# Two-tile layer norms and two-array expert scatters in a two-layer model on one Trainium2 core

## The chip, the cores and the metric

The program runs on one core of one Trainium2 chip. Its time is the device time of one execution in microseconds (us), of which three runs were made. The engines are TensorE (PE in the rows, PEld for its weight loads), VectorE (DVE), ScalarE (ACT), GpSimd (POOL) and SyncE (SP, which here only issues DMAs). DMAs issued by SP go through queue q1, those issued by POOL through queue q0; both are served by the core's 16 DMA engines.

## The reference

A batch of 4 x 1024 tokens of width 256 passes two layers. Each normalises its input and adds an attention-like part and a feed-forward part to it:

```python
x = L0_attn_input_
xn = _layernorm(x, axis=-1)
x = x + _L0_attn_ref(xn, ...) + _L0_ffn_ref(xn, ...)     # chunked state-space scan, ternary-weight feed-forward
xn = _layernorm(x, axis=-1)
x = x + _L1_attn_ref(xn, ...) + _L1_ffn_ref(xn, ...)     # gated delta rule, routed experts
```

The layer norm subtracts the mean over the 256 features and divides by the root of the variance plus 1e-5. The routed part sends each token to 4 of 32 experts, at most 128 tokens to an expert (the tokens past 128 are dropped), multiplies each expert's answer by a weight, and sums the answers on the token's row:

```python
xe = jnp.zeros((E, CAP, D), flat.dtype).at[e_flat, pos].set(flat[tok], mode='drop')
h = relu2(jnp.einsum('ecd,ehd->ech', xe, up_w))
ye = jnp.einsum('ech,edh->ecd', h, down_w)
gathered = jnp.where(valid[:, None], ye[e_flat, jnp.minimum(pos, CAP - 1)], 0.0) * topk_w.reshape(-1)[:, None]
routed = gathered.reshape(T, K, D).sum(axis=1).reshape(B, S, D)
```

A shared expert of width 512 is added for every token.

## The kernel before

The 4096 tokens lie in the free dimension, the 256 features in 2 x 128 partitions (KD = 2); a tile is 512 tokens (TW), so there are 8 tiles (NT). The residual `net_res` stays in SBUF all the time. The stages follow one another, and each ends in a barrier of all engines: load x, layer norm (`ln`), ternary feed-forward (`quant`, `ffn`), scan (`ssm`), layer norm again, delta rule (`kda`, much the longest), routing with the shared expert (`route`), experts (`moe`). No planner orders anything here: every engine runs its own program, written out by hand, in order, and waits on semaphores.

*Layer norm* (lines 111 to 167, called twice). Each engine runs a loop over the 8 tiles. PE sums the features of a tile by a product with a matrix of ones (two matmuls into `mean_ps`, line 132), DVE subtracts the mean (two instructions into `xc`, line 162), ACT squares (two, line 146), PE sums the squares into `var_ps` (line 136), ACT takes Ln (line 149) and Exp (line 152) to get `rstd`, DVE multiplies (two, line 167, into `first_xn`). There is one of each buffer, so only the next tile's mean can run ahead.

*Routing* (from line 2729). SP's program writes the normalised token rows into the DRAM array `table`, zeroes the 128 rows behind the tokens in `table` and in the output (lines 2786 and 2787; unused slots of an expert point there), and then stores the shared expert's rows to the output as they come (line 2790, 32 stores out of two buffers). The number of each expert's token rows comes back as `slots`.

*Experts* (from line 3088). SP loads all expert weights in 16 DMAs. POOL first issues 32 indirect loads (line 3114), one per expert, each fetching 128 rows of 288 floats out of `table` into `moe_xe`. PE, DVE and ACT compute the experts in turn. Then POOL issues 32 indirect stores (line 3120) that add the 128 rows of `moe_y` onto the output rows by DMA:

```python
for e in range(E_N):
    pool.wait_ge(y_set, e + 2)
    if e:
        pool.wait_ge(summed, e * 16)
    pool.indirect_dma_start(out=out, ..., compute_op=ALU.add).then_inc(summed, 16)
```

Two experts may name the same token, so each of these adding scatters waits until the one ahead of it has landed. At the end POOL clears the stage's semaphores.

Of the kernel before, what the change touches and what calls it, by code (L numbers as in the profile page):

```python
# [5 lines left out]
F32 = mybir.dt.float32  # L6
# [104 lines left out]
def layer_norm(nc, name, res, xn, ones):  # L111


    with Scope(nc, name) as s:
        mean_ps, var_ps = s.ps("mean_ps"), s.ps("var_ps")
        xc, sq = s.sb("xc", [P, KD, TW]), s.sb("sq", [P, KD, TW])
        lnv, rstd, eps = s.sb("lnv", [P, TW]), s.sb("rstd", [P, TW]), s.sb("eps", [P, 1])
        mean_ready, centred, squared = s.sem("mean_ready"), s.sem("centred"), s.sem("squared")
        var_ready, rstd_ready, normed, act_step = s.sem("var_ready"), s.sem("rstd_ready"), s.sem("normed"), s.sem("act_step")
        eps_set = s.sem("eps_set")  # L120
        with nc.Block() as block:
# [5 lines left out]
            @block.tensor  # L127
            def _(pe):
                with pe.Fori(0, NT) as i:
                    pe.wait_ge(centred, i * KD + 1)  # L130
                    for k in range(KD):
                        mm = pe.matmul(mean_ps[:], ones[:], res[:, k, ds(i * TW, TW)], start=(k == 0), stop=(k == KD - 1))
                    mm.then_inc(mean_ready, 1)
                    pe.wait_ge(squared, (i + 1) * KD + 1)
                    for k in range(KD):
                        mm = pe.matmul(var_ps[:], ones[:], sq[:, k, :], start=(k == 0), stop=(k == KD - 1))
                    mm.then_inc(var_ready, 1)

            @block.scalar
            def _(act):  # L140
                act.wait_ge(eps_set, 2)
                act.preload_act_table_set("natural_log_exp_and_others")
                with act.Fori(0, NT) as i:
                    for k in range(KD):
                        act.wait_ge(centred, i * KD + k + 2)
                        act.activation(sq[:, k, :], xc[:, k, :], ACT.Square).then_inc(squared, 1)
                    act.wait_ge(var_ready, i + 2)
                    act.wait_ge(rstd_ready, i + 1)
                    act.activation(lnv[:], var_ps[:], ACT.Ln, bias=eps[:, 0:1], scale=1.0 / DM).then_inc(act_step, 1)
                    act.wait_ge(act_step, i + 2)  # L150
# [1242 lines left out]
def delta(nc, res, xd, ones, ident, a):  # L1393
# [20 lines left out]
    with Scope(nc, "kda") as s:  # L1414
# [90 lines left out]
        with nc.Block() as block:  # L1505
# [917 lines left out]
            def _(dve):  # L2423
# [302 lines left out]
                turns(dve, body)  # L2726


def route(nc, res, xn, ident, a, out, table, slots):

# [609 lines left out]
```

## Time and profile before

| | |
|---|---|
| three runs | 6167.98, 6168.15, 6175.29 us; median 6168.15 us |
| profiled execution | 6174.54 us, of which the span from first to last instruction is 6172.8 us |
| granted TensorE clock, mean | 0.914 of full speed |
| first layer norm | 14.1 to 83.4 us of the span |
| second layer norm | 1524.2 to 1591.4 us |
| routing | about 5777 to 5976 us |
| experts | 5980 us to the end |

The profile is one execution. A page of it gives busy time by engine and the chain of work that ended last; the trace behind it answers for any stretch. Times in rows are microseconds from the span's start, means of one instruction are ns. "Idle before" is how long the engine had stood still, and behind it stands what ended that.

### The profile page before, as it was taken

To read this page: it belongs to the slowest core of one execution; us is meant where nothing else is said; L and a number is where in the kernel's file an instruction comes from. 1 tells how busy PE (TensorE), PEld (TensorE's weight loads), DVE (VectorE), ACT (ScalarE), POOL (GpSimd) and SP (SyncE) were. 2 spreads that over 40 slices of the span, in tenths; PEclk is the share of its full clock that TensorE was granted. 3 is DMA by queue.
4 is the path that set the end of the run, shared out by engine and by line. 5 is a ranking of instruction groups with operands and counts; after the bars stand their busy time and mean duration, and the time that the engine had idled before them with its cause. 6 is when DMAs were issued, how large, how long until landed. Compare 5 with 4: busy or idle time off the path is not lost. (4 is left out here: it accounts for less than half of the span.)

```text
span 6172.8 us, 226252 instructions
## 1 busy us (share of the span) xinstructions
PE 5095.3 (83%) x93045; PEld 3164.8 (51%) x93069; DVE 4282.0 (69%) x5477; ACT 3580.2 (58%) x5722; POOL 3455.2 (56%) x2696
## 2 busy tenths in 40 slices
PE   4785888887488999989888889888888998988780
PEld 1332444444155656556555556655555665556560
DVE  5565767665377777778777877877777787877340
ACT  3564555555366666667666666666666666666220
POOL 2346666565365656556665656656665666656143
PEclk6897888888799999999999999999999999999795
DMA  1000000000100000000000000000000000000132
GB/s 48 1 1 12 13 12 14 12 14 6 54 15 13 15 12 15 18 12 15 13 15 12 13 22 12 15 13 15 11 13 22 12 15 12 13 14 7 67 111 30
DMA packets 129822, 116.64 MB, mean 19 GB/s; under 512 B 15216, under 2 KB 122128, under 8 KB 127760
## 3 DMA queue, kind: packets, MB, share of 16 engines
q1 hardware_dynamic: 122640, 92.64, 4.8%
q8 instruction: 804, 13.17, 0.9%
q0 software_dynamic: 6144, 8.92, 0.8%
q14 instruction: 234, 1.92, 0.1%
HBM read 83.92 MB, written 17.60 MB: 16 GB/s over the span
## 5 line engine op out<-in xcount | busy, mean ns | idle before, releaser
L1621 POOL TENSOR_TENSOR kda_kb<-kda_kb,kda_pr 128x512 f32<-128x512 f32 x384 | 478.0, 1245 | 702.1 <-PE kda_bank L1849 482.9
L2568 DVE TENSOR_TENSOR kda_kq<-kda_kq,kda_pr 128x1024 f32<-128x1024 f32 x384 | 655.3, 1707 | 1.7 <-PE kda_bank L1849 0.7
L1633 POOL TENSOR_TENSOR kda_kraw<-kda_kraw,kda_tq 128x1024 f32<-128x1024 f32 x192 | 575.6, 2998 | 54.3 <-ACT kda_tq L2169 54.0
L1627 POOL TENSOR_TENSOR kda_v<-kda_v,kda_tq 128x1024 f32<-128x1024 f32 x192 | 513.7, 2675 | 112.4 <-ACT kda_tq L2154 112.4
L673 POOL TENSOR_TENSOR ssm_wg<-ssm_wg,ssm_gm 128x512 f32<-128x512 f32 x256 | 350.9, 1391 | 305.9 <-ACT ssm_wg L1068 305.6
L1948 PE MATMUL kda_bank<-kda_neg_i,kda_v 128*128 128x128 f32 x1024 | 234.9, 313 | 245.7 <-DVE kda_st L2598 160.3
L2320 ACT ACTIVATE kda_rr<-kda_bank 128x128 f32<-128x128 f32 x512 | 140.7, 275 | 428.9 <-PE kda_bank L1950 427.3
L1948 PEld LDWEIGHTS kda_bank<-kda_neg_i,kda_v 128*128 128x128 f32 x1024 | 178.2, 197 | 408.0 <-issue 305.2
L2586 DVE COPY kda_uu<-kda_bank 128x128 f32<-128x128 f32 x512 | 144.3, 282 | 259.1 <-PE kda_bank L1959 257.5
L1849 PEld LDWEIGHTS kda_bank<-kda_kq,kda_kb 128*32 128x32 f32 x20480 | 214.2, 111 | 173.6 <-issue 153.9
L1819 PE MATMUL kda_bank<-kda_gate,kda_w_o 128*128 128x512 f32 x512 | 296.3, 663 | 4.5 <-DVE kda_gate L2609 3.7
L1849 PE MATMUL kda_bank<-kda_kq,kda_kb 128*32 128x32 f32 x20480 | 247.4, 199 | 50.1 <-DVE kda_la L2550 16.9
L1728 PE MATMUL kda_bank<-kda_xnb,kda_w_v 128*128 (+1 forms) x512 | 282.1, 679 | 2.3 <-DVE kda_kb L2521 2.3
L2489 DVE SCALAR_TENSOR_TENSOR kda_kraw<-kda_raw,kda_tab,kda_kraw 128x1024 f32<-128x1024 f32 x192 | 279.3, 1455 | 2.4
L1959 PEld LDWEIGHTS kda_bank<-kda_rr,kda_inv 128*128 128x128 f32 x1024 | 178.5, 194 | 199.3 <-issue 132.0
L1621 POOL TENSOR_TENSOR kda_kb<-kda_kb,kda_av 128x512 f32<-128x512 f32 x64 | 97.4, 1523 | 306.0 <-PE kda_bank L1849 306.0
L1898 PEld LDWEIGHTS kda_bank<-kda_inv_q,kda_low 32*32 32x32 f32 x16384 | 171.0, 106 | 164.0 <-issue 149.1
L1751 PE MATMUL kda_bank<-kda_xnb,kda_w_qk 128*128 (+1 forms) x512 | 247.3, 606 | 4.5 <-issue 3.5
L1604 POOL TENSOR_TENSOR kda_pr<-kda_av 128x512 f32<-128x512 f32 x64 | 67.9, 1061 | 324.8 <-DVE kda_kq L2568 324.8
L1898 PE MATMUL kda_bank<-kda_inv_q,kda_low 32*32 32x32 f32 x16384 | 207.4, 194 | 43.7 <-issue 42.0
L1739 PE MATMUL kda_bank<-kda_xnb,kda_w_qk 128*128 (+1 forms) x512 | 240.8, 593 | 0.3 <-ACT kda_t L2130 0.3
L1604 POOL TENSOR_TENSOR kda_pr<-kda_pr 128x256 f32<-128x256 f32 (+4 forms) x320 | 230.8, 721 | 15.1
(428 smaller groups left out, 15250.8 us busy)
## 6 DMA issues: line engine op xcount, KB each, us to landing
kda_w_qk<-in_k_wq SPq DMA_DIRECT2D x64, 128.0 KB, 2.3
kda_w_qk<-in_k_wk SPq DMA_DIRECT2D x64, 128.0 KB, 2.2
kda_w_v<-in_k_wv SPq DMA_DIRECT2D x64, 128.0 KB, 2.1
kda_w_o<-in_k_wo SPq DMA_DIRECT2D x64, 128.0 KB, 2.1
ssm_w_in<-in_m_win SPq DMA_DIRECT2D x32, 192.0 KB, 2.7
kda_xnb<-normed SPq DMA_DIRECT2D x5, 1024.0 KB, 5.3
net_res<-in_x SPq DMA_DIRECT2D x1, 4096.0 KB, 12.6
normed<-first_xn SPq DMA_DIRECT2D x1, 4096.0 KB, 11.3
```

What stands on the lines that cost most here:

```text
L673: pool.tensor_tensor(wg[:, n % RING, :], wg[:, n % RING, :], gm[:, u.p, hh // 8, :], ALU.mult).then_inc(m["wg_set"], 1)
L1604: pool.tensor_tensor(out.unsqueeze(2), old[:, :, 0:1], old[:, :, 1:2], ALU.mult).then_inc(m["prod"], 1)
L1621: pool.tensor_tensor(side, side, prods(l, k)[:, :, 1:2].broadcast_to([P, n, hh]), ALU.mult).then_inc(m["kbs"], 1)
L1627: pool.tensor_tensor(v[:, l.p, :], v[:, l.p, :], tq[:, (i - 1) % 2, :], ALU.add).then_inc(m["v_add"], 1)
L1633: pool.tensor_tensor(kraw[:, 1, :], kraw[:, 1, :], tq[:, (i - 1) % 2, :], ALU.add).then_inc(m["q_add"], 1)
L1728: mm = pe.matmul(PB[i][:], w_v[:, l.p, k, :], xnb[:, tok(l.b, k, i)], start=(k == 0), stop=(k == KD - 1))
L1819: pe.matmul(O[i][:], w_o[:, r.p, k * P:(k + 1) * P], gate[:, r.p, half(i)], start=True, stop=True).then_inc(m["out_ps"], 1)
L1849: mm = pe.matmul(out[quad(d), :, c, :, :], kb[:, l.p, cc], split2(kq[:, l.p, :, cc], hh)[:, :, :, 1, :], start=True, stop=True)
L1898: mm = pe.matmul(X1[quad(d), QW + c * QD:QW + (c + 1) * QD], low[quad(d), small(c)], inv_q[quad(d), small(c)], start=True, stop=True)
L1948: mm = pe.matmul(X2[:, 0:P], v[:, r.p, chunk(c)], neg_i[:], start=True, stop=(c == 0))
L2489: ins = dve.scalar_tensor_tensor(out=kraw[:, 0, :], in0=raw[:, 1, 3 - i:3 - i + SEQ], scalar=tab[:, f.p, 7 - i:8 - i], in1=kraw[:, 0, :], ...
L2568: dve.tensor_tensor(side, side, prods(l, k)[:, :, 0:1].unsqueeze(1).broadcast_to([P, 2, n, hh]), ALU.mult).then_inc(m["sc"], 1)
```

## The change

Two stages are rewritten.

In the layer norm every buffer (`mean_ps`, `var_ps`, `xc`, `sq`, `lnv`, `rstd`) becomes a pair used by even and odd tiles, and the loops become straight code. The engines issue the next tile's first half ahead of this tile's second half: PE mean(i+1) then variance(i), ACT square(i+1) then root(i), DVE centre(i+1) then scale(i).

In the experts, even ones add onto the output and odd ones onto a second DRAM array `extra`, so that a scatter waits for the one two ahead of it. POOL's program is interleaved: six loads, then scatter e and load e+6 in turn. `extra` is zeroed during routing by one DMA of SP (new line 2824), and at the end POOL adds it onto the output in four DRAM-to-DRAM DMAs of 1 MB (new line 3173).

```diff
             @block.tensor
-                with pe.Fori(0, NT) as i:
-                    pe.wait_ge(centred, i * KD + 1)
...
+                def mean(i):
+                    if i > 1:
+                        pe.wait_ge(centred, (i - 1) * KD + 1)
...
+                def variance(i):
                     pe.wait_ge(squared, (i + 1) * KD + 1)
+                    if i > 1:
+                        pe.wait_ge(ln_set, i - 1 + 1)
...
+                mean(0)
+                for i in range(NT):
+                    if i + 1 < NT:
+                        mean(i + 1)
+                    variance(i)
...
             @block.scalar
+                square(0)
+                for i in range(NT):
+                    if i + 1 < NT:
+                        square(i + 1)
+                    root(i)
...
             @block.vector
+                def centre(i):
+                    dve.wait_ge(mean_set, i + 2)
+                    if i > 1:
+                        dve.wait_ge(normed, (i - 1) * KD + 1)
+                        dve.wait_ge(squared, (i - 1) * KD + 1)
...
+                centre(0)
+                for i in range(NT):
+                    if i + 1 < NT:
+                        centre(i + 1)
+                    scale(i)
...
                 sp.dma_start(out[T:T + P, :], zero[:, 0:DM]).then_inc(m["trash_out"], 16)
+                sp.dma_start(extra.rearrange("(j p) d -> p j d", p=P), zero[:, 0:DM].unsqueeze(1).broadcast_to([P, TT + 1, DM])).then_inc(m["trash_out"], 16)
...
+    EQ, AHEAD = 4, 6
...
+                def give(e):
+                    pool.wait_ge(y_set, e + 2)
+                    if e > 1:
+                        pool.wait_ge(summed[e % 2], e // 2 * 16)
+                    pool.indirect_dma_start(out=(out, extra)[e % 2], out_offset=bass.IndirectOffsetOnAxis(ap=slots[:, e:e + 1], axis=0), in_=y[:, e, :], in_offset=None,
+                                            compute_op=ALU.add).then_inc(summed[e % 2], 16)
+
+                for e in range(AHEAD):
+                    fetch(e)
                 for e in range(E_N):
...
+                    give(e)
+                    if e + AHEAD < E_N:
+                        fetch(e + AHEAD)
+                for j in range(2):
+                    pool.wait_ge(summed[j], E_N // 2 * 16)
+                for j in range(4):
+                    n = slice(j * (T // 4), (j + 1) * (T // 4))
+                    pool.dma_start(out[n, :], extra[n, :], accum_op=ALU.add, max_dma_last_dim=4096).then_inc(merged, 16)
+                pool.wait_ge(merged, 4 * 16)
```

On ACT, in the layer norm before, one pass of the loop holds the whole work of a tile (`sq` the squares, `lnv` the Ln, `rstd` the Exp):

```order
L143 ISA
L146 ACTIVATE ln_sq<-ln_xc 128x512
L145 REGISTER_ALU
L146 ACTIVATE ln_sq<-ln_xc 128x512
L147 REGISTER_ALU
L148 REGISTER_ALU
L149 ACTIVATE ln_lnv<-ln_var_ps,ln_eps 128x512
L151 REGISTER_ALU
L152 ACTIVATE ln_rstd<-ln_lnv 128x512
L143 REGISTER_ALU
L143 COMPARE_AND_BRANCH
```

Now the squares of tiles 0 and 1 come first, and from then on each pair of squares stands ahead of the tile before it:

```order
L162 ACTIVATE ln_sq<-ln_xc 128x512 x4
L168 ACTIVATE ln_lnv<-ln_var_ps,ln_eps 128x512
L170 ACTIVATE ln_rstd<-ln_lnv 128x512
L162 ACTIVATE ln_sq<-ln_xc 128x512 x2
L168 ACTIVATE ln_lnv<-ln_var_ps,ln_eps 128x512
L170 ACTIVATE ln_rstd<-ln_lnv 128x512
L162 ACTIVATE ln_sq<-ln_xc 128x512 x2
L168 ACTIVATE ln_lnv<-ln_var_ps,ln_eps 128x512
```

So the Ln and Exp of tile i are queued behind the squares of tile i+1. DVE has the same shape, `xc` (centre) of tile i+1 ahead of `first_xn` (scale) of tile i:

```order
L189 SCALAR_TENSOR_TENSOR ln_xc<-ln_mean_ps,net_res 128x512 x4
L196 TENSOR_TENSOR first_xn<-ln_xc,ln_rstd 128x512 x2
L189 SCALAR_TENSOR_TENSOR ln_xc<-ln_mean_ps,net_res 128x512 x2
L196 TENSOR_TENSOR first_xn<-ln_xc,ln_rstd 128x512 x2
L189 SCALAR_TENSOR_TENSOR ln_xc<-ln_mean_ps,net_res 128x512 x2
L196 TENSOR_TENSOR first_xn<-ln_xc,ln_rstd 128x512 x2
```

There, too, one tile's last step and the next but one's first step stand back to back.

On POOL, in the experts, the loads (`moe_xe<-table`) and scatters stood in two blocks, 32 of each:

```order
L107 ISA x31
L102 UNCONDITIONAL_BRANCH
L3110 UNCONDITIONAL_BRANCH
L3114 DMA moe_xe<-table,slots_slots 128x288 x32
L3120 DMA out_rows<-moe_y,slots_slots 4224x256 x32
L3099 UNCONDITIONAL_BRANCH
```

Now they alternate, and the scatters alternate between the two arrays (a piece out of the middle):

```order
L3160 DMA extra<-moe_y,slots_slots 4224x256
L3153 DMA moe_xe<-table,slots_slots 128x288
L3160 DMA out_rows<-moe_y,slots_slots 4224x256
L3153 DMA moe_xe<-table,slots_slots 128x288
L3160 DMA extra<-moe_y,slots_slots 4224x256
L3153 DMA moe_xe<-table,slots_slots 128x288
```

A scatter no longer stands behind all 32 loads, and 26 loads now stand behind scatters.

## Rows read from the trace of the kernel before

**Rows 1.** The page, chain of work that ended last, by line (its end)

```profile
DMA out_rows<-moe_y,slots_slots 2%; POOL moe_xe L3114 0%; DMA moe_xe<-table,slots_slots 0%; PE moe_U L3142 0%; PE moe_Y L3149 0%; PE moe_TR L3132 0%; POOL out_rows L3120 0%; POOLq L3119 0%; ACT moe_y L3170 0%; SPq L96 0%
```

**Rows 2.** Windows, both layer norms: length, busy (count) by engine, PEclk, DMA share, GB/s

```profile
14.10:83.40 69.30, 42.74 (x64) 15.78 (x64) 20.70 (x33) 21.62 (x33) 0.00 (x0) 0.83 0.00 0
1524.20:1591.40 67.20, 39.89 (x64) 14.58 (x64) 20.70 (x33) 21.63 (x33) 0.00 (x0) 0.82 0.00 0
```

**Rows 3.** Timeline, second layer norm, one tile: start, length, engine, line, [idle before]

```profile
1559.43 1.29 DVE L167 TENSOR_TENSOR first_xn<-ln_xc,ln_rstd 128x512 f32 x2 [4.43 <-ACT ln_rstd L152]
1560.87 1.29 DVE L162 SCALAR_TENSOR_TENSOR ln_xc<-ln_mean_ps,net_res 128x512 f32<-128x512 f32 x2
1561.59 1.23 ACT L146 ACTIVATE ln_sq<-ln_xc 128x512 f32<-128x512 f32 x2 [2.35 <-DVE ln_xc L162]
...
1563.40 0.19 PEld L136 LDWEIGHTS ln_var_ps<-ln_sq,net_ones 128*128 128x128 f32 x1 [0.24 <-issue]
...
1564.97 0.69 ACT L149 ACTIVATE ln_lnv<-ln_var_ps,ln_eps 128x512 f32<-128x512 f32 x1 [2.15 <-PE ln_var_ps L136]
...
1566.59 1.29 DVE L167 TENSOR_TENSOR first_xn<-ln_xc,ln_rstd 128x512 f32 x2 [4.43 <-ACT ln_rstd L152]
```

**Rows 4.** Timeline, both layer norms: first matmuls and last steps

```profile
14.43 3.77 PE L132 MATMUL ln_mean_ps<-net_res,net_ones 128*128 x4 [14.43 <-SPq L96]
...
20.55 1.98 PE L136 MATMUL ln_var_ps<-ln_sq,net_ones 128*128 128x512 f32 x4 [2.34 <-ACT ln_sq L146]
...
82.07 1.29 DVE L167 TENSOR_TENSOR first_xn<-ln_xc,ln_rstd 128x512 f32 x2 [6.05 <-ACT ln_rstd L152]
...
1524.53 3.78 PE L132 MATMUL ln_mean_ps<-net_res,net_ones 128*128 x4 [5.37 <-SPq L96]
...
1590.04 1.29 DVE L167 TENSOR_TENSOR first_xn<-ln_xc,ln_rstd 128x512 f32 x2 [5.86 <-ACT ln_rstd L152]
```

**Rows 5.** Timeline of POOL, experts: first and last loads, then scatters

```profile
5979.99 1.18 POOL L3114 DMA_INDIRECT moe_xe<-table,slots_slots  x1 [28.31 <-SPq L96]
...
6019.10 0.95 POOL L3114 DMA_INDIRECT moe_xe<-table,slots_slots  x1 [0.30 <-issue]
6020.35 1.65 POOL L3120 DMA_INDIRECT out_rows<-moe_y,slots_slots  x1 [0.30 <-ACT moe_y L3170]
6024.78 1.58 POOL L3120 DMA_INDIRECT out_rows<-moe_y,slots_slots  x1 [2.78 <-ACT moe_y L3170]
...
6159.32 1.56 POOL L3120 DMA_INDIRECT out_rows<-moe_y,slots_slots  x1 [3.37 <-issue]
```

**Rows 6.** The chain in order of time, one scatter: start, us, what

```profile
6149.90 3.74 DMA out_rows<-moe_y,slots_slots
...
6153.69 0.71 issue
```

**Rows 7.** Timeline of ACT, experts: the first weighted answer

```profile
5992.06 0.47 ACT L3170 ACTIVATE moe_y<-moe_Y,moe_xe 128x256 f32<-128x256 f32 x1 [0.58 <-PE moe_Y L3149]
```

**Rows 8.** Windows, while weights and loads run: columns as in rows 2

```profile
5980.00:6000.00 20.00, 12.35 (x76) 10.95 (x77) 6.88 (x20) 6.04 (x17) 15.38 (x16) 0.70 0.97 365
```

**Rows 9.** Groups by line, 5979 to 6173: busy, mean ns, idle before

```profile
L3185 DVE COPY moe_xt<-moe_TR 128x256 f32<-128x256 f32 x32 | 13.6, 424 | 16.0 <-PE moe_TR L3132 14.6
```

**Rows 10.** DMA view of 6060 to 6150, scatters alone: packets, MB, share of 16 engines

```profile
q0 software_dynamic: 2880, 2.62, 25.8%
```

**Rows 11.** DMA view, whole run: issues, KB each, median us to landing

```profile
second_xn<-normed SPq DMA_DIRECT2D x1, 4096.0 KB, 12.7
moe_xe<-table,slots_slots POOLq DMA_INDIRECT x32, 5.5
```

**Rows 12.** DMA view of 5808 to 5833, stores of 1 KB rows by SP

```profile
q1 hardware_dynamic: 4208, 4.06, 46.2%
```

**Rows 13.** Timeline of SP, routing: the last zero store, the first result store

```profile
5832.66 0.47 SPq L2787 DMA_DIRECT2D out_rows<-route_zero  x1
...
5850.43 112.90 SPq L2790 DMA_DIRECT2D out_rows<-route_y_sb  x32
```

More of the change, by code:

```diff
@@ L139, in _, with square @@
+                pe.wait_ge(eps_set, 2)
+                mean(0)
[3 more added lines that the diff above has]
+                    variance(i)
             @block.scalar
             def _(act):
+                def square(i):
+                    for k in range(KD):
+                        act.wait_ge(centred, i * KD + k + 2)
+                        if i > 1:
+                            act.wait_ge(var_set, i - 1 + 1)
+                        act.activation(sq[:, i % 2, k, :], xc[:, i % 2, k, :], ACT.Square).then_inc(squared, 1)
@@ L141, in _, with root @@
+                def root(i):
+                    act.wait_ge(var_set, i + 2)
+                    if i > 1:
+                        act.wait_ge(normed, (i - 1) * KD + 1)
+                    act.activation(lnv[:, i % 2, :], var_ps[i % 2][:], ACT.Ln, bias=eps[:, 0:1], scale=1.0 / DM).then_inc(ln_set, 1)
+                    act.wait_ge(ln_set, i + 2)
+                    act.activation(rstd[:, i % 2, :], lnv[:, i % 2, :], ACT.Exp, scale=-0.5).then_inc(rstd_set, 1)
                 act.wait_ge(eps_set, 2)
@@ L142, in _ @@
                 act.preload_act_table_set("natural_log_exp_and_others")
[L143 to L150, printed above, removed]
-                    act.wait_ge(normed, i * KD + 1)
-                    act.activation(rstd[:], lnv[:], ACT.Exp, scale=-0.5).then_inc(rstd_ready, 1)
+                square(0)
@@ new lines, in scale @@
+                def scale(i):
+                    dve.wait_ge(rstd_set, i + 2)
+                    dve.wait_ge(centred, (i + 1) * KD + 1)
+                    for k in range(KD):
+                        dve.tensor_tensor(xn[:, k, tok(i)], xc[:, i % 2, k, :], rstd[:, i % 2, :], ALU.mult).then_inc(normed, 1)
+                dve.memset(eps[:], 1e-5).then_inc(eps_set, 1)
+                centre(0)
[3 more added lines that the diff above has]
+                    scale(i)
@@ L3085, in _, with experts @@
                 dve.wait_ge(m["slots_set"], 2)
-def experts(nc, ident, a, out, table, slots):
-    EQ = 4
+def experts(nc, ident, a, out, extra, table, slots):
+    EQ, AHEAD = 4, 6
     with Scope(nc, "moe") as s:
```

55 lines of the change are left out of this document (22 added, 33 removed).

## The prediction

> **What bounds the kernel now.** The change touches two stages of a long chain of stages with barriers between them, so what a stage loses or gains in length goes into the time one for one. I first read the page's chain of waits: its named end is not an engine but DMA, the adding scatters of the experts, 2% of 6172.8 us [rows 1]. Then the windows of the layer norms: 69.3 and 67.2 us, and no engine full in them. PE is busy 42.7 and 39.9 us, DVE 20.7, ACT 21.6, with a granted clock of 0.83 and 0.82, that is, about a third of the time at 1.2 GHz and the rest at 2.4 GHz [rows 2]. They are bound by latency. The timeline shows the ring that each tile goes round: scale, centre, squares, variance, Ln, Exp, scale again, 7.16 us at full clock (1559.43 to 1566.59), while DVE stood idle for 4.43 us of it [rows 3]. Last, POOL's timeline in the experts: 32 loads from 5979.99, one per 1.25 us, the first scatter only at 6020.35, and from 6024.78 to 6159.32 30 more periods of 4.48 us each, in which POOL works 1.56 us [rows 5]. The chain shows what fills a period: 3.74 us of DMA and 0.71 us of issue [rows 6]. The last scatter lands at about 6159.32 + 3.73 = 6163.05.
>
> **Layer norms.** Two tiles in work remove the wait of centre(i+1) for nearly all of tile i's ring. But look at the order of the instructions. On ACT root(i) is queued behind square(i+1), square(i+1) needs centre(i+1), and on DVE centre(i+1) is queued behind scale(i-1), which needs root(i-1). So one ring through both engines remains, once per tile: scale to centre 1.44 us (1560.87 - 1559.43), centre to squares 0.72, two squares to the Ln behind them 1.23 + 0.04 for the gap, Ln to scale 1.62 (1566.59 - 1564.97) [rows 3]. That is 5.05 us a tile in place of 7.16. PE is not in this ring as long as it keeps pace: a matmul pass takes 0.19 + 0.24 = 0.43 us at full clock [rows 3], twice that, 0.86, at half clock, and a tile has eight, so 3.44 or 6.9 us. At full clock the ring decides (5.05), at half clock PE (6.9).
>
> Ends at full clock, first norm: the first matmul stays at 14.43 and the first squares end at 20.5 as before [rows 4]. PE now does mean(1) before variance(0), which costs about a us: variance(0) ends near 23.4, Ln(0) starts near 23.7, scale(0) at 25.3. Six tiles on, scale(6) starts at 25.3 + 6 x 5.05 = 55.6. The last has no squares ahead of it: Ln(6) at 54.0, variance(7) beside it until 55.7, Ln(7) at 56.0, scale(7) from 57.6 to 58.9. Before, the last scale ended at 82.07 + 1.29 = 83.36, so 24.4 us go. The second norm begins at 1524.53 and ended at 1591.33; 44.5 us after its start is 1569.0, so 22.3 go [rows 4]. Together 46.7. From this the half clock takes something back. In 14 tile periods each half-speed one costs 6.9 - 5.05 = 1.85 us; with a quarter of them slow it is 6.5 us. I take a quarter rather than the present third, since PE has fewer and shorter pauses. **Term: -40 us, bounds -18 (all tiles at 6.9 us) and -47.** The straight code also drops the loop's branches, worth at most the 0.15 us gaps at a tile's turn; that is inside the bounds.
>
> **Experts, loads and scatters.** Six loads go out from 5979.99 to 5987.5. The first answer is ready at 5992.06 + 0.47 = 5992.53 [rows 7], because the first load lands late: the DMA engines are 0.97 busy with weights [rows 8]. That stays so. POOL wakes 0.71 us later [rows 6], and scatter 0 starts at 5993.2, 27 us earlier than now. From here a turn of POOL is one scatter and one load: 1.56 + 0.30 + 0.95 + 0.30 = 3.11 us [rows 5]. A scatter waits for the one two ahead, issued 6.2 us before, and that needs 3.74 + 0.71 = 4.45 us, so POOL, not the landing, sets the pace. 26 turns take 80.9 us. The last six scatters have no loads beside them; two per 4.48 us, so five periods of 2.24 are 11.2 us. Landing of the last is 3.7. While the weights still run (to about 6010) a scatter may land as slowly as a load does, 5.5 us and more [rows 11], and then the wait shows; I add 3 us, bounds 0 and 8. Sum: 5993.2 + 3 + 80.9 + 11.2 + 3.7 = 6092.0, against 6163.05: 71 us less. The loads do not come late: load e+6 has six turns, 18.7 us, to land (5.5) and to be computed (first load to first answer took 12.5 with the slow landing).
>
> A rule of the Trainium skill speaks against this part. By rows 5, two scatters that POOL issued beside DVE's copies took 1.65 and 1.58 us, alone 1.56; in the new order 26 stand beside them, 26 x 0.05 = 1.3 us. "SBUF — State Buffer", section "SBUF: two separate sides", says that GpSimd cannot write DMA descriptors while VectorE runs an instruction in a two-port mode. If each of the 26 lost a whole DVE copy of 0.42 us [rows 9], it would be 11 us. The two scatters that ran beside such copies do not bear that out.
>
> **The merge.** This is new, and nothing in the trace adds DRAM onto DRAM. Four DMAs of 1 MB: POOL wakes 0.71 us after the last landing, issues the first in 1.6 us (as a scatter), the rest beside its transfer, and about 1 us passes after the last byte (a scatter's 3.74 less 1.56 for issue and 1.16 for its 131 KB at the rate below). The transfer of 4.19 MB itself is bounded by two rows. A plain 4 MB move takes 12.7 us as a whole [rows 11]. The scatters, the only DMAs that add, used 25.8% of the engines for 90 us to move 2.62 MB in rows of 1 KB [rows 10], 8.9 us per MB, so 37 us. The merge is cut into pieces of 4 KB, so what a scatter loses per row counts less, and what it loses per byte counts fully. I take 27, a little above the middle. Merge: 0.7 + 1.6 + 27 + 1 = 30 us. The stage's DMAs end at 6092 + 30 = 6122 against 6163. **Term: -41 us, bounds -58 and -26.** The Trainium skill prices a DMA issued by GpSimd at 2.0 us plus its bytes over 436 GB/s ("DMA: Bandwidth & Descriptors", "Anatomy of one DMA — SWDGE (gpsimd) path"); by that the merge would be an estimated 11.6 us and the whole some 15 us faster than my sum. That fit is for plain loads into SBUF, and no run here shows it for adding.
>
> **The zero fill.** SP issues it right behind the zero store at 5832.66 [rows 13], and it stands ahead of the result stores in the same queue. It is 4.33 MB in 1 KB rows. SP's stores of such rows moved 4.06 MB in 46.2% of 25 us, 11.6 us [rows 12], so the fill is 12.3 us and is done near 5846. The first result store is issued at 5850.43 [rows 13]: nothing waits. 0 us, with 4 us of cover. Without that cover ACT would wait for its two store buffers, PE for ACT, and routing would end later.
>
> **Sum.** -40 - 41 = -81 us on 6174.54 of the profiled execution. That one was 6.4 us above the median of the runs, so on the median 6168.15 I forecast 6087 us.
>
> **Rivals.** (a) *The two scatters don't overlap.* They share one queue, and if an engine's adds finish in order with all before them, the period stays 4.48: 5993.2 + 3 + 31 x 4.48 + 3.7 + 30 = 6169, 6 us later than now; with the norms 6134. For it: no row shows two adds in flight. Against: they fill the engines to 26% only. This is also the case where the change doesn't do what it says. 6%. (b) *The norms' PE stays at half clock*, -18 in place of -40: 6109. For it: a third of the time is at that level now [rows 2]. Against: the tile of rows 3 ran at full clock although PE paused in it. 12%. (c) *The fill runs at a fraction of its rate*, since it reads one source row over and over, say 44 us: stores and PE slip by some 30 us, 6117. Against: rows 12. 5%. (d) *Slower.* The place is the merge: if its pieces go to one DMA engine in place of 16, 27 us become 432, and the time is 6087 + 405 = 6492. It decides from 108 us on, where the merge eats the 81. Indirect DMAs of POOL with 128 rows spread well; this DMA has another form, 256 rows of 4 KB, but that divides evenly too. 4%. (e) *The merge near the plain move* and a full clock, 6066: 8%.
>
> My forecast has the remaining 65%. Its own range is 6072 to 6104. The range is 6060 to 6122, between the best of both bounds (6168 - 105 = 6063) and the worst (6168 - 44 = 6124), and takes in (b), (c) and (e). A measurement can tell about 0.2%, 12 us, from no change. Faster by more than that: 0.95; within: 0.01; slower: 0.04.
>
> **What would show it.** In the changed profile: in a norm, squares(i+1) end right before Ln(i), with 5.05 us from scale to scale at clock 1.0 and 6.9 at 0.5; if 3.5 is seen, my ring through ACT and DVE is wrong. POOL: first scatter near 5993 less 40 for the shorter norms, 3.11 us apart, with no "idle <-DMA" in the first 26 turns but the earliest. A scatter landing of 3.7 beside another. One span of about 27 us at the end with DMA full and nothing else. The SP store of results unmoved against the fill. Wrong would be: a merge outside 12 to 37 us, a routing stage longer than now, or a length change in stages that were not touched.

## The result, and the profile after

The changed kernel took 6091.23 us (median of four runs, 6082.13 to 6099.62), the kernel before beside it 6168.06. The ratio is 0.9873, 95% interval 0.9856 to 0.989, so 77 us less. Forecast were 6087 in a range of 6060 to 6122. The total was right partly by luck: two terms were short and one was missing, and these nearly cancelled.

Stage lengths from the two traces, in us. A layer norm runs from its first matmul to the start of its last scale instruction, the experts from POOL's first load to the end, every other stage from where the one ahead ends; scan, delta rule and routing begin with the first DMA that SP issues for them (routing with the load of the normalised input, some 15 us ahead of what the table above the prediction calls routing). "Placed" is a column for later: by how many instructions TensorE's program is shifted, ahead of the delta rule, against the kernel before.

| kernel | span | clock | norm 1 | feed-forward | scan | norm 2 | store | delta rule | routing | experts | placed |
|---|---|---|---|---|---|---|---|---|---|---|---|
| before | 6172.8 | 0.914 | 68.3 | 407.6 | 1034.2 | 66.2 | 19.8 | 4151.9 | 217.6 | 192.8 | 0 |
| after | 6080.3 | 0.920 | 39.7 | 408.3 | 1028.2 | 41.8 | 19.8 | 4162.0 | 218.0 | 147.7 | 222 |

The edited stages lost 53.0 and 45.1 us, 98 together. The delta rule, whose source no edit touches, grew by 10 although the mean clock was higher.

**Layer norms.** The windows of both norms (columns as in [rows 2]):

```profile
14.80:55.20 40.40, 31.38 (x64) 12.36 (x64) 20.66 (x32) 20.97 (x33) 0.00 (x0) 1.00 0.00 0
1490.60:1533.50 42.90, 33.58 (x64) 12.96 (x64) 20.70 (x33) 20.86 (x33) 0.00 (x0) 0.89 0.00 0
```

PE is now busy for over three quarters of a norm, at clocks of 1.00 and 0.89. The lower clock of the second norm stands at its two ends. First matmuls and last variance, first norm and then second:

```profile
14.85 5.74 PE L136 MATMUL ln_mean_ps<-net_res,net_ones 128*128 128x512 f32 x8 [14.85 <-SPq L96]
50.51 1.98 PE L144 MATMUL ln_var_ps<-ln_sq,net_ones 128*128 128x512 f32 x4 [2.62 <-ACT ln_sq L162]
```

```profile
1490.96 6.66 PE L136 MATMUL ln_mean_ps<-net_res,net_ones 128*128 128x512 f32 x8 [5.42 <-SPq L96]
1527.33 3.47 PE L144 MATMUL ln_var_ps<-ln_sq,net_ones 128*128 128x512 f32 x4 [2.62 <-ACT ln_sq L162]
```

So the second norm took 2.2 us more than the first; its turns in between ran as fast.

One turn of the second norm in the timeline, which answers to [rows 3]:

```profile
1505.51 1.29 DVE L196 TENSOR_TENSOR first_xn<-ln_xc,ln_rstd 128x512 f32<-128x512 f32 x2 [1.94 <-ACT ln_rstd L170]
...
1506.89 1.29 DVE L189 SCALAR_TENSOR_TENSOR ln_xc<-ln_mean_ps,net_res 128x512 f32<-128x512 f32 x2
1507.61 1.23 ACT L162 ACTIVATE ln_sq<-ln_xc 128x512 f32<-128x512 f32 x2 [2.14 <-DVE ln_xc L189]
1508.75 0.67 ACT L168 ACTIVATE ln_lnv<-ln_var_ps,ln_eps 128x512 f32<-128x512 f32 x1
1508.89 1.99 PE L144 MATMUL ln_var_ps<-ln_sq,net_ones 128*128 128x512 f32 x4 [0.91 <-ACT ln_sq L162]
1509.45 0.63 ACT L170 ACTIVATE ln_rstd<-ln_lnv 128x512 f32<-128x512 f32 x1
1510.11 1.29 DVE L196 TENSOR_TENSOR first_xn<-ln_xc,ln_rstd 128x512 f32<-128x512 f32 x2 [1.93 <-ACT ln_rstd L170]
```

A turn is 4.60 us (1510.11 - 1505.51). The ring is the predicted one: scale to centre 1.38, centre to squares 0.72, squares to Ln 1.14 (no gap, ACT waits for nothing before Ln), Ln to scale 1.36. PE still pauses for 0.91.

**Experts.** POOL's timeline: the start, two steady turns, the last six scatters and the merge, against [rows 5].

```profile
5932.65 1.25 POOL L3153 DMA_INDIRECT moe_xe<-table,slots_slots  x1 [28.31 <-SPq L96]
...
5944.98 1.66 POOL L3160 DMA_INDIRECT out_rows<-moe_y,slots_slots  x1 [4.82 <-ACT moe_y L3222]
...
5953.91 1.58 POOL L3160 DMA_INDIRECT out_rows<-moe_y,slots_slots  x1 [2.77 <-DMA out_rows<-moe_y,slots_slots]
...
5961.82 1.59 POOL L3160 DMA_INDIRECT out_rows<-moe_y,slots_slots  x1 [1.85 <-DMA out_rows<-moe_y,slots_slots]
...
6028.73 1.59 POOL L3160 DMA_INDIRECT extra<-moe_y,slots_slots  x1 [0.30 <-issue]
6030.62 0.99 POOL L3153 DMA_INDIRECT moe_xe<-table,slots_slots  x1 [0.30 <-issue]
6031.91 1.59 POOL L3160 DMA_INDIRECT out_rows<-moe_y,slots_slots  x1 [0.30 <-issue]
6033.81 1.57 POOL L3160 DMA_INDIRECT extra<-moe_y,slots_slots  x1 [0.30 <-issue]
6036.27 1.55 POOL L3160 DMA_INDIRECT out_rows<-moe_y,slots_slots  x1 [0.89 <-DMA out_rows<-moe_y,slots_slots]
...
6042.66 1.55 POOL L3160 DMA_INDIRECT extra<-moe_y,slots_slots  x1 [0.30 <-issue]
6047.03 3.71 POOL L3173 DMA_DIRECT2D out_rows<-extra  x4 [2.81 <-DMA extra<-moe_y,slots_slots]
```

After the one at 5961.82 and up to 6031.91 no scatter waits for a DMA, and turns follow each other in 3.18 us (6031.91 - 6028.73). Before, a scatter was late every 4.48 us; now it is POOL that issues without a break. The chain in order of time (start, us, what; compare [rows 6]) shows an early scatter beside the weight loads and the last one:

```profile
5944.98 8.13 DMA out_rows<-moe_y,slots_slots
...
6042.66 3.77 DMA extra<-moe_y,slots_slots
```

The DMA view of 6040 to 6081, in 40 slices of 1.03 us, is the merge:

```profile
DMA  7229470069999999999999999999400000000000
GB/s 90 38 15 121 27 101 0 0 76 172 172 200 224 204 200 232 200 208 228 200 212 220 208 212 212 216 208 208 84 0 0 0 0 0 0 0 0 0 0 0
q0 software_dynamic: 1520, 4.59, 61.1%
```

DMA is full for about 21 us, at some 205 GB/s. The merge's first packet starts at 6048.7 and its last ends at 6069.7, 21.0 us for 4.19 MB. From the last scatter's landing (6046.43) to the merge's (6070.03) it is 23.6 us.

**Zero fill.** SP's timeline, against [rows 13]:

```profile
5785.40 0.46 SPq L2823 DMA_DIRECT2D out_rows<-route_zero  x1
5785.90 0.46 SPq L2824 DMA_DIRECT2D extra<-route_zero  x1
5803.09 112.90 SPq L2827 DMA_DIRECT2D out_rows<-route_y_sb  x32
```

The first result store follows the last zero store by 17.8 us before (5850.43 - 5832.66) and 17.7 now (5803.09 - 5785.40), and the 32 stores take 112.90 in both.

Two lines of the page of before, then two of after: packets and MB of the queues that carry instructions.

```profile
q8 instruction: 804, 13.17, 0.9%
q14 instruction: 234, 1.92, 0.1%
```

```profile
q8 instruction: 795, 13.03, 0.9%
q14 instruction: 132, 1.08, 0.1%
```

A packet of q8 is 16.4 KB (13.17 MB by 804). The trace of before has 194,000 instructions of TensorE (93,069 weight loads, about as many matmuls, 8,000 others) out of 226,252, so that the larger queue, q8, should be TensorE's, with 68 bytes to an instruction (13.17 MB by 194,000) and some 240 instructions to a packet. A later run bears this out: where TensorE's program alone is changed (*before, PE shifted*), q8 goes to 795 packets and q14 stays at 234.

### The profile page after: what moved, and what is told of

The parts are those of the page before. It is cut to its first block and busy times, and to the rows that moved or that the text cites. A ratio compares the mean times of both kernels' runs of the same rounds, so it can differ in the third digit from the quotient of the medians.

```text
span 6080.3 us, 225969 instructions
## 1 busy us (share of the span) xinstructions
PE 5114.7 (84%) x93069; PEld 3177.5 (52%) x93069; DVE 4286.2 (70%) x5477; ACT 3581.3 (59%) x5722; POOL 3446.1 (57%) x2700
```

## The experiments

All stages of the twelve kernels, as above (us, of one profiled execution each):

| kernel | span | clock | norm 1 | feed-forward | scan | norm 2 | store | delta rule | routing | experts | placed |
|---|---|---|---|---|---|---|---|---|---|---|---|
| norms alone | 6131.6 | 0.918 | 41.7 | 407.7 | 1027.4 | 39.4 | 19.8 | 4169.1 | 218.5 | 193.3 | 222 |
| experts alone | 6133.1 | 0.917 | 67.2 | 407.4 | 1040.5 | 67.1 | 19.8 | 4153.0 | 218.0 | 145.7 | 0 |
| after, again | 6099.3 | 0.920 | 39.6 | 408.0 | 1031.6 | 41.8 | 19.8 | 4171.9 | 224.1 | 148.0 | 222 |
| three tiles | 6089.9 | 0.918 | 33.8 | 408.7 | 1035.3 | 33.9 | 19.9 | 4177.6 | 218.1 | 148.0 | 222 |
| old norms straight | 6173.5 | 0.919 | 60.2 | 407.7 | 1037.0 | 60.9 | 19.8 | 4162.4 | 216.9 | 194.3 | 210 |
| norms padded | 6147.3 | 0.915 | 41.8 | 435.6 | 1034.4 | 39.3 | 43.4 | 4173.0 | 218.0 | 147.3 | 222 |
| merge in 1 KB | 6111.2 | 0.916 | 39.5 | 407.9 | 1037.4 | 39.5 | 19.8 | 4185.2 | 217.4 | 150.0 | 222 |
| one array | 6155.1 | 0.912 | 39.7 | 408.2 | 1034.5 | 39.5 | 19.7 | 4180.7 | 218.8 | 199.0 | 222 |
| before, PE shifted | 6191.5 | 0.916 | 67.7 | 414.4 | 1031.1 | 66.7 | 26.0 | 4158.7 | 218.7 | 193.5 | 222 |
| three tiles, ten ahead | 6069.3 | 0.924 | 33.4 | 408.6 | 1038.1 | 32.3 | 20.3 | 4157.3 | 220.5 | 144.1 | 222 |
| same, PE +34 | 6061.9 | 0.916 | 32.8 | 408.2 | 1038.5 | 33.7 | 19.7 | 4150.4 | 219.4 | 144.5 | 256 |
| same, PE +98 | 6041.7 | 0.919 | 33.3 | 408.9 | 1036.8 | 32.8 | 20.5 | 4136.5 | 213.8 | 144.5 | 320 |

### The parts one by one

Norms alone is the kernel before with the new `layer_norm`; experts alone has the new routing and experts stages with the old `layer_norm`. The core of the first, and of the second:

```diff
-                with pe.Fori(0, NT) as i:
+                for i in range(NT):
+                    if i + 1 < NT:
+                        mean(i + 1)
+                    variance(i)
```

```diff
+                for e in range(AHEAD):
+                    fetch(e)
...
+                    give(e)
+                    if e + AHEAD < E_N:
+                        fetch(e + AHEAD)
```

The third is the changed kernel once more.

> The kernel before with the new layer norm alone. In the profiles the two norms are 28.5 and 24.2 us shorter. Theory A (what a stage loses goes into the time one for one, the other stages are as they were): 6168 - 53 = 6115 us. Theory B (the unchanged stages behind the norms run some 10 to 20 us longer once the norms are shorter, whatever the experts do): 6125 to 6135 us, and the stretch from the end of the second norm to the first expert load is longer than the 4388.7 us of before.

> The kernel before with the new experts and zero fill alone; the norms are the loops of before. In the profile after, the experts take 45 us less. Theory A: 6168 - 45 = 6123 us. Theory B (what is given back comes from shorter norms): also 6123, and the unchanged stretches are as before. Theory C (the new experts or the fill lengthen other stages): above 6130, with the routing stage longer.

> The changed kernel once more, to have it on the same chip as the others. It had 6082 to 6100 in four runs, its gain -77 by the medians, where the two stages give -98. If the missing 20 us are given back in the unchanged stages, this profile shows 5824.4 us for them together (1440.8 + 4385.6 less the barrier parts) plus 10 to 20; if they are scatter between executions, the median comes nearer to 6070.

Measured against 6179.4 us of the kernel before on the same chip: norms alone 6140.5 (0.9934, 0.9919 to 0.995), 39 us less; experts alone 6129.0 (0.9913, 0.9898 to 0.9928), 50 less; the changed kernel 6098.2 (0.9865, 0.9847 to 0.9883), 81 less. The parts add up to 89, with the intervals near enough to 81. But the norms alone gave 39 where their two stages show 53.4 (68.3 + 66.2 - 41.7 - 39.4). The experts gave 50 where the stage shows 47, which is within the interval. What is given back comes with the norms, in the delta rule: 4169 and 4172 against 4152 and 4153.

### A third tile in work

```diff
-        mean_ps, ... = [s.ps(f"mean_ps{j}") for j in range(2)], ...
-        xc, sq = s.sb("xc", [P, 2, KD, TW]), s.sb("sq", [P, 2, KD, TW])
+        mean_ps, ... = [s.ps(f"mean_ps{j}") for j in range(3)], ...
+        xc, sq = s.sb("xc", [P, 3, KD, TW]), s.sb("sq", [P, 2, KD, TW])
...
-                    if i + 1 < NT:
-                        centre(i + 1)
+                    if i + 2 < NT:
+                        centre(i + 2)
```

The mean goes ahead by two tiles in the same way.

> The changed kernel with three centred buffers and three banks for the mean: mean and centre run two tiles ahead, so the centre that the squares need no longer stands behind the last scale. Theory ring (scale to centre to squares to Ln to scale, 4.6 us a tile in the profile after, comes from the order of the queues): the ring spans two tiles, PE's eight passes of 0.43 us decide, 3.5 us a tile at full clock, each norm about 8 us shorter, together -15 us on the changed kernel. Theory latency (4.6 us is what a tile's own dependences cost): no change in the norms.

6091.8 us (0.9859, 0.984 to 0.9877). The norms are 33.8 and 33.9 us, 5.9 and 7.9 less than with two tiles. Of these 14 us only 6 arrived in the time (6098.2 to 6091.8), and the intervals, some 11 us to either side, don't tell the two apart. In the timeline, two scales with a centre between them:

```profile
1507.45 1.29 DVE L197 TENSOR_TENSOR first_xn<-ln_xc,ln_rstd 128x512 f32<-128x512 f32 x2 [0.76 <-ACT ln_rstd L171]
1507.59 1.88 PE L144 MATMUL ln_var_ps<-ln_sq,net_ones 128*128 128x512 f32 x4
1508.84 1.29 DVE L190 SCALAR_TENSOR_TENSOR ln_xc<-ln_mean_ps,net_res 128x512 f32<-128x512 f32 x2
...
1510.89 1.29 DVE L197 TENSOR_TENSOR first_xn<-ln_xc,ln_rstd 128x512 f32<-128x512 f32 x2 [0.76 <-ACT ln_rstd L171]
```

A turn is now 3.44 us (1510.89 - 1507.45), eight matmul passes of 0.43. With the ring through ACT and DVE cut, PE is the bound, which shows that this ring set the 4.60.

### Where the gain in the norms went: two wrong suspects

The loops written out, with the buffers and order of before:

```diff
-                with pe.Fori(0, NT) as i:
+                for i in range(NT):
...
-                with act.Fori(0, NT) as i:
+                for i in range(NT):
...
-                with dve.Fori(0, NT) as i:
+                for i in range(NT):
```

> The kernel before, with only the three loops over tiles in the layer norm written out as straight code; still one of each buffer, so the norms should stay near 68 and 66 us. The question is where 10 to 25 us of the gain in the norms went: in the kernels with the new norms the delta-rule stage, whose code is untouched, lasted 4162 to 4178 us, in those with the old norms 4152 and 4153. Theory A, placement: straight code has another size, so all later code lies elsewhere, and the stage's instructions come at another cost. Then this kernel's delta-rule stage lasts about 4162 to 4175 although its norms are old, and its time is 10 to 20 us above the kernel before. Theory B, timing: the stage is longer because the norms are shorter (the heat, or the point in time at which it begins). Then it lasts 4152, and the time is within 5 us of the kernel before.

6172.7 us against 6176.8 (0.9989, 0.9979 to 0.9999). The norms are 8.1 and 5.3 us shorter by this alone, which my expectation had missed; the delta rule is 4162.4.

The changed norms made as long as the old ones:

```diff
+                for n in range(PADS):        # 38 and 33
+                    if n:
+                        dve.wait_ge(pad, n + 1)
+                    dve.tensor_tensor(sq[:, 0, 0, :], xc[:, 1, 0, :], rstd[:, 1, :], ALU.mult).then_inc(pad, 1)
```

> The changed kernel, with a chain of 38 and 33 dependent VectorE multiplies of about 0.75 us behind the last scale of the first and second norm, so that each norm stage lasts about as long as it did before, with the new, straight code. Theory A, placement of code: the delta-rule stage stays near 4162 to 4172, and the time is about 6091 + 53 = 6144. Theory B, timing: the delta-rule stage is back at about 4152, and the time is near 6134, the same as the kernel with the experts changed alone. If the padding multiplies turn out longer or shorter than 0.75 us, the norm stages change by 38 and 33 times the difference, and the stages are compared each by itself.

6157.4 us (0.9972, 0.996 to 0.9984), above both figures. The padding shows in the table as longer feed-forward and store windows; first norm and feed-forward together are 477.4 us (475.9 before), second norm and store 82.7 (86.0). With the stages' starts back in place the delta rule is still 4173.0. So neither the shorter norms nor the time at which the stage begins makes it longer; the stages of norms, feed-forward, store and experts are 47 us shorter than before, the kernel is only 19 us faster (6157.4 - 6176.8), so 28 are lost. Both kernels have straight code in common. The other thing that changed on the page, q14's packets (234 to 132), cannot be it either: the padded kernel's page has 233.

### What moved: TensorE's pauses

The stage's groups by line (busy, mean ns | idle before) give the place. First of before, then of after:

```profile
L1890 PE MATMUL kda_bank<-kda_invt_q,kda_la 32*32 32x32 f32 x16320 | 196.0, 194 | 10.2 <-issue 8.2
L2267 ACT ACTIVATE kda_low<-kda_bank 128x256 f32<-128x256 f32 x255 | 97.8, 384 | 148.2 <-PE kda_bank L1890 140.4
```

```profile
L1926 PE MATMUL kda_bank<-kda_invt_q,kda_la 32*32 32x32 f32 x16256 | 200.4, 194 | 33.5 <-issue 31.7
L2303 ACT ACTIVATE kda_low<-kda_bank 128x256 f32<-128x256 f32 x254 | 97.7, 385 | 178.7 <-PE kda_bank L1926 171.0
```

These matmuls come in groups of 64, and ACT copies a group's result. (The stretches of these lines hold 253 to 255 of the stage's 256 groups.) PE stands still for 23 us more inside them, for no semaphore ("issue"), and ACT waits 30 us longer. The timeline shows how: a group is cut in two. Before, in a group of L1898; then after, in one of L1926, which is L1890 of before:

```profile
3154.32 0.32 PE L1898 MATMUL kda_bank<-kda_inv_q,kda_low 32*32 32x32 f32 x14
3155.26 0.63 PE L1898 MATMUL kda_bank<-kda_inv_q,kda_low 32*32 32x32 f32 x50 [0.62 <-issue]
```

```profile
3160.09 0.74 PE L1926 MATMUL kda_bank<-kda_invt_q,kda_la 32*32 32x32 f32 x62
3162.19 0.24 PE L1926 MATMUL kda_bank<-kda_invt_q,kda_la 32*32 32x32 f32 x2 [1.36 <-issue]
```

Such pauses are not all loss, for TensorE's waits for other engines get shorter behind them. The page's line of the largest one, before and after:

```profile
L1948 PE MATMUL kda_bank<-kda_neg_i,kda_v 128*128 128x128 f32 x1024 | 234.9, 313 | 245.7 <-DVE kda_st L2598 160.3
```

```profile
L1984 PE MATMUL kda_bank<-kda_neg_i,kda_v 128*128 128x128 f32 x1024 | 234.5, 312 | 219.0 <-DVE kda_st L2634 144.4
```

Over the whole stage TensorE was idle for 470 us before (4151.9 less 3681.8 busy) and for 469 after (4162.0 less 3693.2), so here it is the busy time that grew. The pauses mark where the code lies; their sum is not the time lost.

The cuts keep their places from turn to turn. Counted over the timeline from 1700 to 5600 us, pauses of over 0.4 us put down to issue are 79 (134 us in sum) before and 90 (142) with the experts alone; at L1898 they stand most often 50, 34 and 26 matmuls before a group's end. They are 108 (154) after, and 115, 114, 117, 110, 113, 121 and 125 in the seven others with the new norms, at the same line 33, 17 and 9 before the end. (Where the expectations say 80 and 110, three are counted twice.) That is 17 matmuls, or 34 instructions, on; the straight loops have 27, 11 and 3, 23 matmuls on. By the traces a norm is 134 instructions of TensorE written out, 128 with the old order, and 23 as a loop, so the two norms add 222 (or 210) to its program, and 256 less 222 is 34, less 210 is 46. So the cuts lie 256 instructions apart, which fits the 240 or so of a packet of q8. They don't only move, though: the costliest place after, two matmuls before the end of a group of L1926 (18 pauses, 22 us), has no pause 17 matmuls earlier in the kernel before. This was by now a theory with a number, and could be tested in both directions.

### The placement of TensorE's code

TensorE's program alone is made longer, by waits for a semaphore long passed, behind the matmuls of each norm. Two waits compile to one instruction; 220, 32 and 96 waits a norm give 222, 34 and 98 instructions in all.

```diff
+                for _ in range(220):          # in the loop kernel before; 32 and 96 in the others
+                    pe.wait_ge(squared, 2)
```

The other three kernels have three tiles in work and `EQ, AHEAD = 4, 10`.

> The kernel before, with TensorE's program alone made longer: behind each layer norm's loop it waits 220 times for a semaphore that has long passed, which compiles to 111 extra instructions a norm, 222 ahead of the delta rule, the same as straight code adds. Instructions come to TensorE in packets of 16 KB (the page: 804 of them, 13.17 MB), 256 instructions of 64 bytes if one takes that, so 222 places the packets' borders 34 instructions, 17 matmuls, further on in the delta rule's code. Theory A, placement on TensorE: the pauses of TensorE that the profile puts down to 'issue' (over 0.4 us, 80 in the stage before, 110 after the change) move from 50, 34 and 26 matmuls before the end of a group of 64 to 33, 17 and 9, as in the changed kernel, and the stage goes from 4152 to 4162 to 4180 us. The waits themselves cost about 3 to 6 us a norm; the time is 15 to 35 us above the kernel before. Theory B, the form of the code on the other engines, or chance between two profiles: pauses and stage stay as before, and the time is 6 to 12 us above.

> Three tiles in work in the norms, and ten expert loads ahead of the first scatter in place of six. The four more loads fit into the 4.8 us that POOL waited for the first answer, and four more scatters at the end are without a load beside them, 2.24 us apart in place of 3.19: 3.8 us less than three tiles alone, which took 6091.81. About 6088. Rival: the early scatters are paced by slow landings beside the weights, and the waits (2.8 and 1.9 us) grow by what the loads no longer take: no gain.

> The kernel with three tiles and ten ahead, with 34 instructions more on TensorE ahead of the delta rule (17 spare waits behind each norm's matmuls, where TensorE is idle), which makes the shift against the kernel before 256 instructions, one whole packet. Theory A: the pauses stand where they stood before the change (50, 34, 26 matmuls before a group's end), the delta rule is back at about 4152 us, and the time is 10 to 25 us below the same kernel without the 34, about 6070. Theory B: within 5 us of it.

> The same with 98 instructions more on TensorE, 64 past the place of the kernel before: a third place of the borders, of which no run tells whether it is good or bad. By theory A the pauses stand 32 matmuls further from a group's end or wrap into the next group, and the stage may take anything from below 4150 to 4185 us; if it differs from both others by over 5 us at an equal norm and expert stage, placement sets it. By theory B it is within 5 us of the other two.

Against 6179.4 us of before: *before, shifted* 6212.2 us (1.0058, 1.0043 to 1.0073), *three tiles, ten ahead* 6082.9 (0.9854, 0.9835 to 0.9872), *+34* 6063.6 (0.9815, 0.9799 to 0.9831), *+98* 6040.1 (0.9776, 0.9761 to 0.979).

*Before, shifted* is 33 us slower, of which the waits themselves are 13 (first norm and feed-forward 482.1 against 475.9, second norm and store 92.7 against 86.0); 20 are left. Its pauses became 118 (168 us), at 33 and 17. *+34* is 19 us faster than the same kernel without, and its pauses became 82 (129 us), at 50, 34 and 26. The group of above, of these two:

```profile
L1892 PE MATMUL kda_bank<-kda_invt_q,kda_la 32*32 32x32 f32 x16192 | 198.1, 194 | 38.4 <-issue 36.7
```

```profile
L1930 PE MATMUL kda_bank<-kda_invt_q,kda_la 32*32 32x32 f32 x16256 | 195.2, 194 | 9.6 <-issue 7.6
```

The old kernel has the new one's idle time and the new kernel the old one's, and only instructions that do nothing were added. In the table the delta rule's two lengths differ by less than the times: single executions scatter with the clock, and *three tiles, ten ahead* was profiled at 0.924, the highest here. Over all traces the places part: at 0 and 256 the delta rule took 4150.4, 4151.9 and 4153.0 us (clock 0.914 to 0.917), at 222 between 4157.3 (0.924) and 4185.2 (0.916), eight of these nine traces above 4158. How much single traces scatter show four of the nine that have the same TensorE program up to the stage's end (after, after again, merge in 1 KB, one array): 4162.0 to 4185.2. An estimate of the stage at full clock, its length less the part of TensorE's busy time that its granted clock (0.957 to 0.966) took, gives 3994 to 4005 us at 0 and 256, 4032 at 210, 4018 to 4034 at 222 and 3991 at 320.

*+98* is 43 us faster than without, and its delta rule is 4136.5, shorter than in the kernel before: a third place, better than both. (The two profiled executions are 28 us apart, 21 of them in the delta rule and 7 in routing.) Its pauses are again where the theory puts them, at L1938 18 and 2 matmuls before a group's end, 32 on from 50 and 34, but there are 110 (146 us), more than in the slower *+34*. So the count doesn't order the times, and why this place is better is not shown. In the straight-loop kernel, 128 pauses (183 us) go with a loss of about 9.

Ten loads ahead did what was expected: experts 144.1 us in place of 148.0.

### The merge's pieces, and one array

```diff
-    pool.dma_start(out[n, :], extra[n, :], accum_op=ALU.add, max_dma_last_dim=4096).then_inc(merged, 16)
+    pool.dma_start(out[n, :], extra[n, :], accum_op=ALU.add, max_dma_last_dim=1024).then_inc(merged, 16)
```

> The changed kernel, with the merge of the second array cut into pieces of 1 KB in place of 4 KB. My bound of 37 us took the rate of the adding scatters, 8.9 us per MB of engine time in rows of 1 KB. Theory A, a cost per piece: in 4 KB pieces the transfer took about 20 us, in 1 KB pieces it takes near 37, and the experts' stage is about 17 us longer than in the changed kernel (147.7 us, so about 165). Theory B, a cost per byte: the transfer stays near 20 us, and the slow scatters owe their rate to something else, as their descriptors written by software for each row.

This kernel and the next ran once each, so only their stages are compared. The experts took 150.0 us, 2 more than with 4 KB. The DMA view of 6060 to 6111, slices of 1.3 us, has a plateau of 21 us:

```profile
GB/s 101 113 55 56 91 4 97 65 36 58 57 93 0 0 47 139 198 195 198 195 201 198 196 199 199 200 196 198 198 198 198 73 0 0 0 0 0 0 0 0
```

A cost per piece can't be what makes the scatters slow: with four times the pieces the transfer took 23.1 us from first to last packet in place of 21.0, 10% more. What makes a scatter take 8.9 us of engine time per MB where the merge takes 5.0 (21.0 us for 4.19 MB) was not found.

```diff
-    if e > 1:
-        pool.wait_ge(summed[e % 2], e // 2 * 16)
-    pool.indirect_dma_start(out=(out, extra)[e % 2], ...
+    if e:
+        pool.wait_ge(summed[(e - 1) % 2], (e + 1) // 2 * 16)
+    pool.indirect_dma_start(out=out, ...
```

> The changed kernel, with every scatter into the output and each waiting for the one before it, as before the change; loads and scatters still alternate, and the second array is still zeroed and merged, so the merge costs the same. It tells what overlapping two scatters is worth apart from the interleaving with loads. By my sum the period goes from 3.11 to 4.48 us in 26 turns and from 2.24 to 4.48 in the last six: the last scatter is issued 26 x 1.3 + 5 x 2.24 = 45 us later, about 153 us after the first load in place of 108, and the experts last about 193 us in place of 148. Rival: the 27 us from the earlier start are the larger part, and with the loads beside them the scatters are paced by loads in any case, so the stage is longer by under 20 us.

The experts took 199.0 us, the last scatter 161.4 us after the first load in place of 110.0 (6042.66 - 5932.65). A turn:

```profile
6048.30 1.59 POOL L3160 DMA_INDIRECT out_rows<-moe_y,slots_slots  x1 [1.74 <-DMA out_rows<-moe_y,slots_slots]
6050.19 0.99 POOL L3153 DMA_INDIRECT moe_xe<-table,slots_slots  x1 [0.31 <-issue]
6052.88 1.59 POOL L3160 DMA_INDIRECT out_rows<-moe_y,slots_slots  x1 [1.69 <-DMA out_rows<-moe_y,slots_slots]
```

4.58 us a turn, a load in it at no cost. Before, the last scatter came 179.3 us after the first load. So starting scatters early, between the loads, is worth 18 us, and letting two overlap 51, of which the merge takes 24 back. The rival (the pace is the loads' in any case) is out.

## Why the prediction was right, point by point

**Experts, loads and scatters.** Predicted from first load to last landing 112.0 us (6092.0 - 5980.0), measured 113.8 (6042.66 + 3.77 - 5932.65). First answer: 12.3 us after the first load, 13.2 predicted, since POOL woke 0.27 and not 0.71 after ACT. Slow landings beside the weights: 2.5 + 1.5 = 4.0 us of wait, 3 predicted; they took 8.13 us and not 5.5. Turns: 3.19 us, 3.11 predicted, 2.1 over 26. Last six: 10.75, 11.2 predicted. The step "POOL, not the landing, sets the pace" holds, and rival (a) is refuted by *one array*.

**The rule on GpSimd's descriptors.** Scatters in the stretch with DVE's copies took 1.59 us, alone at the end 1.56: 26 x 0.03 = 0.8 us, 1.3 predicted. The 11 us that the prediction drew from the Trainium skill ("SBUF — State Buffer", "SBUF: two separate sides") did not come. That is no test of that rule, which is about VectorE in a two-port mode: the copies of this stage read PSUM (`moe_TR`), and no row tells in which mode they ran, so the prediction's use of the rule was open from the start.

**The merge.** 23.6 us from the last scatter's landing to the merge's, 30 predicted; the transfer 21.0 in place of 27. The failed step is the sentence "what it loses per byte counts fully": the scatters' share of engine time per MB is not a price of adding. The bounds held the value. The estimate of 11.6 us for the whole from the Trainium skill's figures ("DMA: Bandwidth & Descriptors", "Anatomy of one DMA — SWDGE (gpsimd) path") is half of what was measured; for this adding move from DRAM to DRAM it doesn't hold. Experts term: -45, with -41 predicted.

**Zero fill.** 0 us, as said; neither the stores nor routing moved. Rival (c) is out, as are (d) and, with 23.6 us against a plain move's 12.7 [rows 11], the merge half of (e).

**Layer norms.** -53 us in place of -40, outside the bound of -47. The ring was named rightly, and *three tiles* shows it. Two terms were mis-sized.

The first is the sum at full clock: 44.5 us from a norm's first matmul to its end, where the first norm took 40.4 (55.20 - 14.85), 4.1 less. The six turns gave 2.7 of it (4.61 us and not 5.05), the start 1.7: scale(0) came 9.2 us after the first matmul and not 10.9, because mean(1) was done (20.59) before the squares of tile 0 (20.62) and didn't delay variance(0); the last tile took 0.2 more. In the turn, Ln to scale was 1.36 and not 1.62, scale to centre 1.38 and not 1.44, and squares to Ln 1.14 and not 1.27, which was my own figure, as no row of before has the two back to back. "The straight code also drops the loop's branches, worth at most the 0.15 us gaps" was too small a price for the loops: *old norms straight*, with one tile in work, turns in 6.86 us (1535.15 - 1528.29) in place of 7.16, with 1.45 from Ln to scale and 1.38 from scale to centre. So the loops explain 0.23 of these two links; the last 0.09 at Ln to scale is open.

The second is "with a quarter of them slow it is 6.5 us". In the first norm the clock was 1.00 throughout. In the second it was at half at both ends, not in the turns, and cost 2.2 us. Together 2 x 4.1 + 6.5 - 2.2 = 12.5 of the 13 us. Rival (b) is refuted.

**The rest of the program at nothing.** This step stood nowhere in the sum, and that was its fault. It was worth about +20 us: 20 by *before, shifted*, 19 by *+34*, 14 from norms alone (53.4 in the stages, 39 in the time), 28 from norms padded, 17 to 21 from the changed kernel (98 in the stages, 81 and 77 in the time). "A length change in stages that were not touched" was named as something that would make me wrong; it occurred. So the total came out right as -53 - 45 + 20 = -78 where I had -40 - 41 = -81: 17 us too little gain and 20 of loss that I had not seen. That these cancel is luck.

## What to carry to other kernels

A change in how many instructions of TensorE stand ahead of a long stage can move that stage by tens of us either way (here in 6100), so compare the lengths of stages that weren't edited, and if one moved, look for pauses put down to issue at fixed places inside groups of short matmuls; waits for a semaphore long passed, put where TensorE idles, move them; 32 or 96 a norm lengthened norms, feed-forward and store together by at most 1 us, 220 by 13. A ring of queues is read from the order of the instructions on each engine, and its links from the trace, but links taken from a loop with registers were longer here than those of straight code (7.16 and 6.86 us a turn). Two scatters that may hit the same row overlap if they go to two arrays, and the second array is worth its merge where the saved waits (here 51 us) exceed it (24).

## What the runs showed of the hardware that I had not expected

- TensorE's instructions arrive in packets of 16.4 KB, by the shifts 256 instructions, and in a stretch of small matmuls (64 in 0.74 us) it can stand still for 0.4 to 1.4 us in the middle of a group. A shift of 222 instructions cost 20 us in 6180 (0.3%), one of 256 gave them back, and one of 320 made the kernel 43 us (0.7%) faster than 222. Beside these and 0 only 210 was tried; whether a better place exists, and why one border costs more than another, stays open.
- A DMA that adds DRAM onto DRAM moved 4.19 MB in 21.0 us in pieces of 4 KB and in 23.1 us in pieces of 1 KB, with about 205 and 198 GB/s in the middle of it.
- Adding scatters of 128 rows overlap when two are in flight: beyond the weight loads each still lands in 3.5 to 4.1 us, with 3.6 to 3.8 before, also with a load between them.
- The fastest kernel run here, three tiles in work, ten loads ahead and 98 spare instructions on TensorE, took 6040.1 us, 139 less than the kernel before beside it. By the ratios (0.9776 against 0.9865 and 0.9873) it is some 57 us below the changed one.
